# Two-pass construction of the routing index table, with paired column layout, in an AdaLN block with a mixture of experts

**Profiler page.** The page is one execution under the profiler, slowest core; times in us unless marked ns, Lnnn a source line. Parts: engine busy times, 40 slices in busy tenths (PEclk is TensorE's granted clock), DMA queues, the critical chain, the costliest instruction groups (busy, mean ns, idle before and its releaser), DMA issues.

```text
span 664.6 us, 12419 instructions
## 1 busy us (share of the span) xinstructions
PE 595.9 (90%) x4086; PEld 552.6 (83%) x4086; DVE 459.2 (69%) x1059; ACT 270.8 (41%) x481; POOL 395.2 (59%) x462
## 2 busy tenths in 40 slices
PE   4877788888847978999999999999999999999994
PEld 2666788888845556998998998998998998999994
DVE  2775777777776814777877767987668877677653
ACT  4356565665541403543443423443415243433210
POOL 5278877877858447066565557666566754562223
PEclk9899999999976677999999999999999999999997
DMA  7469122122220127247347347557348455332213
GB/s 256 148 205 331 49 95 83 59 95 73 71 95 18 3 72 239 86 78 208 74 65 209 63 74 217 112 87 215 72 70 227 81 145 141 73 60 47 24 22 37
DMA packets 54298, 72.66 MB, mean 109 GB/s; under 512 B 9048, under 2 KB 45788, under 8 KB 53984
## 3 DMA queue, kind: packets, MB, share of 16 engines
q0 software_dynamic: 17488, 31.16, 24.4%
q1 hardware_dynamic: 35920, 39.16, 17.9%
q10 hardware_dynamic: 832, 1.58, 0.7%
HBM read 47.84 MB, written 24.04 MB: 108 GB/s over the span
## 4 chain that ended last, share of the span: by engine, by line
PE 64%; DVE 11%; POOL 9%; issue 9%; ACT 3%; DMA 2%; DVEq 1%; ACTq 0%; POOLq 0%; SPq 0%
PE psum L326 19%; PE psum L328 18%; PE psum L327 18%; PE psum L947 3%; PE psum L962 3%; PE psum L846 2%; POOL rs_xy L376 2%; DVE glo L1325 2%; DMA wraw<-attn_wT 1%; ACT z L692 1%; DVE W1lo L1308 1%; DVE st_y L351 1%; DVE ghi L1323 1%; DVE ysb L1154 1%; ACT yn L733 1%
## 5 line engine op out<-in xcount | busy, mean ns | idle before, releaser
L633 POOL DMA_INDIRECT out<-yb,scur x77 | 123.8, 1608 | 146.2 <-DVE yb L1297 134.5
L775 ACT ACTIVATE g<-psum,b1c 128x512 f32<-128x512 f32 (+2 forms) x168 | 101.7, 613 | 131.2 <-PE psum L328 127.3
L326 PE MATMUL psum<-W2hi,ghi 128*128 128x256 f32 (+1 forms) x536 | 151.9, 283 | 0.9 <-DVE yu L1293 0.9
L328 PE MATMUL psum<-W2hi,glo 128*128 128x256 f32 (+1 forms) x536 | 151.5, 283 | 0.0
L327 PE MATMUL psum<-W2lo,ghi 128*128 128x256 f32 (+1 forms) x536 | 151.2, 282 | 0.0
L326 PE MATMUL psum<-hThi,W1hi 128*128 128x512 f32 (+3 forms) x336 | 119.8, 356 | 2.9 <-issue 2.9
L328 PE MATMUL psum<-hThi,W1lo 128*128 128x512 f32 (+3 forms) x336 | 117.4, 349 | 0.0
L327 PE MATMUL psum<-hTlo,W1hi 128*128 128x512 f32 (+3 forms) x336 | 117.1, 348 | 0.0
L615 POOL DMA_INDIRECT xg<-token_rows,gcur x80 | 91.5, 1144 | 40.0 <-POOL gcur L608 21.8
L1325 DVE TENSOR_TENSOR glo<-g,ghi 128x512 fp32r<-128x512 f32 (+2 forms) x168 | 100.6, 599 | 5.8
L326 PEld LDWEIGHTS psum<-W2hi,ghi 128*128 128x128 f32 (+1 forms) x536 | 101.1, 189 | 1.8 <-DVE yu L1293 1.6
(11 more groups left out here) (176 smaller groups left out, 1066.9 us busy)
## 6 DMA issues: line engine op xcount, KB each, us to landing
W1raw<-w SPq DMA_DIRECT2D x8, 1024.0 KB, 4.9
W2raw<-w SPq DMA_DIRECT2D x8, 1024.0 KB, 9.7
X<-x SPq DMA_DIRECT2D x16, 256.0 KB, 3.3
token_rows<-GB SPq DMA_DIRECT2D x16, 256.0 KB, 2.8
out<-x SPq DMA_DIRECT2D x16, 256.0 KB, 2.2
token_rows<-h SPq DMA_DIRECT2D x16, 256.0 KB, 2.6
out<-zeros SPq DMA_DIRECT2D x1, 1280.0 KB, 7.5
xg<-token_rows,gcur POOLq DMA_INDIRECT x80, 3.8
```

Source lines behind the costliest of these rows:

```text
L326: eng.matmul(dst, lh, rh, start=(i == 0), stop=False)
L328: mm = eng.matmul(dst, ll, rh, start=False, stop=(i == n - 1))
L633: pool.indirect_dma_start(out=out, out_offset=bass.IndirectOffsetOnAxis(ap=scur[:, t:t + 1].bitcast(U32), axis=0), in_=yb[:, t, :], in_off ...
L775: act.activation(g32[m % NG][:, 0:n], psum[:, m % 4, 0:n], ACT.Gelu_apprx_tanh, bias=b1c[:, e, m:m + 1]).then_inc(s_gelu, 1)
```

**Starting point.**

| what | value |
|---|---|
| time, median of 3 runs | 666.66 us (665.96 to 666.67) |
| profiled execution: time, span | 666.3 us, 664.6 us |
| TensorE matmuls, busy | 595.9 us, 90% of the span |
| VectorE busy | 459.2 us, 69% |
| GpSimd busy | 395.2 us, 59% |
| ScalarE busy | 270.8 us, 41% |
| chain that ended last, by engine | PE 64%, DVE 11%, POOL 9%, issue 9% |
| PE psum L947 (the 64 table matmuls) on that chain | 3% |

**Reference program.**

```python
# attention-like part: layer norm, four projections, a scan over the sequence, gate, output projection; x is the residual
xt = x.reshape(T, Dx)                                # T = 4096 tokens, Dx = 256
logits = xt @ Wg + bg                                # E = 8 experts
probs = jax.nn.softmax(logits, axis=-1)
gate_vals, exp_idx = jax.lax.top_k(probs, K)         # K = 2
gate_vals = gate_vals / jnp.sum(gate_vals, axis=-1, keepdims=True)
capacity = int(np.ceil(CF * T * K / E))              # 1229 slots for each expert
eidx = exp_idx.T.reshape(-1)
gv = gate_vals.T.reshape(-1)
oh = jax.nn.one_hot(eidx, E, dtype=jnp.int32)
pos = jnp.sum((jnp.cumsum(oh, axis=0) - oh) * oh, axis=-1)
keep = pos < capacity
...
buf = buf.at[eidx, pos_c].add(jnp.where(keep[:, None], xk, 0.0))     # gather of each expert's tokens
h = jax.nn.gelu(jnp.einsum('ecd,edf->ecf', buf, W1) + b1[:, None, :], approximate=True)
ye = jnp.einsum('ecf,efd->ecd', h, W2) + b2[:, None, :]              # F = 1024
...
gathered = ye[eidx, pos_c] * (gv * keep.astype(gv.dtype))[:, None]   # and back to the tokens
```

**Change tried.** The table is made in two passes. `oheq0` and `ohcp0` hold the first expert's 10 tiles for all 64 blocks; 64 matmuls of 20 columns make this part in bank 2, and its indices are computed at once. The other seven experts' 70 tiles follow in `oheq` and `ohcp`, with 64 matmuls of 140 columns into bank 4, and their indices are made by `tables()`, which VectorE runs after the split of the first two tiles of rows. The one-hot tiles are laid out so that blocks stand in pairs beside each column (a step of 2 elements instead of 8 for the matmul's operands). All multiplications by the block's number are on VectorE.

The low parts of the first weights are made by VectorE instead of GpSimd, and ScalarE makes the high parts one step earlier. The first chunk of the first expert is handled in halves of two tiles: gather, transposes, split and the first four W1 blocks. `spin` is called for 6 and 12 matmuls instead of 10, 24 and 24. The second expert's weights are loaded before the gates are stored, W2 ahead of W1, without a wait for the first gathers. GpSimd reads the indices from the tables, with no copy of them first.

```diff
--- before.py
+++ after.py
@@ -94,7 +94,9 @@
...
-        iob = sb("iob", [P, P, JC], BF16, srt)
+        PAIR = 2
+        JP = JC // PAIR
+        iob = sb("iob", [P, P, PAIR], BF16, srt)
@@ -214,9 +216,12 @@
...
-        ohlo = sb("ohlo", [P, J // JC, P, JC], BF16, sr)
-        oheq = sb("oheq", [P, J // JC, NC, JC], BF16, sr)
-        ohcp = sb("ohcp", [P, J // JC, 2, NC, JC], BF16, sr)
+        NR = NC - ET
+        ohlo = sb("ohlo", [P, J // JC, JP, P, PAIR], BF16, sr)
+        oheq0 = sb("oheq0", [P, J // PAIR, ET, PAIR], BF16, sr)
+        ohcp0 = sb("ohcp0", [P, 2, J // PAIR, ET, PAIR], BF16, sr)
+        oheq = sb("oheq", [P, J // JC, JP, NR, PAIR], BF16, sr)
+        ohcp = sb("ohcp", [P, J // JC, 2, JP, NR, PAIR], BF16, sr)
...
@@ -302,10 +307,21 @@
...
+        def in_pairs(row, a, n, width):
+            pairs = row[:, a:a + n].rearrange("p (a b) -> p a b", b=PAIR)
+            return pairs.unsqueeze(2).broadcast_to([P, n // PAIR, width, PAIR])
...
+        FIRST = 2
+        def gathered(e, o, c):
+            return 16 * (CHUNKS[c][1] * (e // 2 + 1) - (FIRST if (o, c) == (0, 0) else 0))
...
@@ -746,11 +731,13 @@
             act.wait_ge(s_rc, 13)
-            act.activation(iob[:], io[:].unsqueeze(2).broadcast_to([P, P, JC]), ACT.Copy).then_inc(s_iob, 1)
+            act.activation(iob[:], io[:].unsqueeze(2).broadcast_to([P, P, PAIR]), ACT.Copy).then_inc(s_iob, 1)
             act.wait_ge(s_dl, 1)
             act.activation(rm["ex"][:], rm["dl"][:], ACT.Exp).then_inc(s_exp, 1)
+            act.wait_ge(s_eq0, 1)
+            act.activation(ohcp0[:, 0], oheq0[:], ACT.Copy, scale=pcol[:, 0:1]).then_inc(s_p0, 1)
             for n in range(J // JC):
-                act.wait_ge(s_oh, 2 * n + 1)
+                act.wait_ge(s_eq, n + 1)
                 act.activation(ohcp[:, n, 0], oheq[:, n], ACT.Copy, scale=pcol[:, 0:1]).then_inc(s_ohp, 1)
@@ -760,6 +747,16 @@
...
                 q = NCH * e + c
+                if q == 0:
+                    act.wait_ge(s_trf, 1)
+                    for k in range(KD):
+                        act.activation(hThi[:, k, at(o, c, 0, FIRST * P)], psum[:, 6 + k, 0:FIRST * P], ACT.Copy)\
+                            .then_inc(s_thif, 1)
+                    act.wait_ge(s_tr, 1)
+                    for k in range(KD):
+                        act.activation(hThi[:, k, at(o, c, FIRST * P)], psum[:, 6 + k, FIRST * P:n], ACT.Copy)\
+                            .then_inc(s_thi, 1)
+                    return
                 act.wait_ge(s_tr, q + 1)
...
@@ -931,38 +927,56 @@
...
             pe.wait_ge(s_w1hi, 1)
-            spin(10)
+            spin(6)
             pe.wait_ge(s_ohd, 4)
...
             pe.matmul(psum[:, 1, :], onesb[:], ohf, start=True, stop=True).then_inc(s_cnt, 1)
-            spin(24)
+            spin(12)
+            first_slots = psum[:, 2, 0:2 * ET].rearrange("p (a c) -> p a c", a=2)
+            pe.wait_ge(s_p0, 1)
+            pe.wait_ge(s_j0, 1)
             for n in range(J // JC):
-                pe.wait_ge(s_oh, 2 * n + 2)
+                pe.wait_ge(s_lo, n + 1)
+                for j in range(JC):
+                    a, b = j // PAIR, j % PAIR
+                    mm = pe.matmul(first_slots, ohlo[:, n, a, :, b], ohcp0[:, :, n * JP + a, :, b],
+                                   start=(n == 0 and j == 0), stop=(n == J // JC - 1 and j == JC - 1))
+            mm.then_inc(s_slots0, 1)
+            other_slots = psum[:, 4, 0:2 * NR].rearrange("p (a c) -> p a c", a=2)
+            for n in range(J // JC):
                 pe.wait_ge(s_ohp, n + 1)
-                pe.wait_ge(s_ohj if n % 2 == 0 else s_ohj1, n // 2 + 1)
+                pe.wait_ge(s_ohj, n + 1)
                 for j in range(JC):
-                    mm = pe.matmul(psum[:, 2, 0:2 * NC], ohlo[:, n, :, j],
-                                   ohcp[:, n, :, :, j].rearrange("p a c -> p (a c)"),
+                    a, b = j // PAIR, j % PAIR
+                    mm = pe.matmul(other_slots, ohlo[:, n, a, :, b], ohcp[:, n, :, a, :, b],
                                    start=(n == 0 and j == 0), stop=(n == J // JC - 1 and j == JC - 1))
             mm.then_inc(s_slots, 1)
-            spin(24)
...
                 q = NCH * e + c
-                pe.wait_ge(s_gat[o][c], 16 * n * (e // 2 + 1))
+                pe.wait_ge(s_gat[o][c], gathered(e, o, c))
                 need(pe, s_thi, KD * q)
...
                 for k in range(KD):
-                    for i in range(n):
+                    for i in range(FIRST if q == 0 else 0, n):
                         tr = pe.transpose(psum[:, 6 + k, i * P:(i + 1) * P], xg[o][:, t0 + i, k * P:(k + 1) * P],
...
+            def first_rows():
+                pe.wait_ge(s_first, 16 * FIRST)
+                for k in range(KD):
+                    for i in range(FIRST):
+                        tr = pe.transpose(psum[:, 6 + k, i * P:(i + 1) * P], xg[0][:, i, k * P:(k + 1) * P], ident[:])
+                tr.then_inc(s_trf, 1)
@@ -983,12 +998,29 @@
...
+                def columns(dst, ms, a, b, done):
+                    product(pe, dst[:, a:b], [(W1hi[:, k, ms], W1lo[:, k, ms], hThi[:, k, at(o, c, a, b)],
+                                               hTlo[:, k, at(o, c, a, b)]) for k in range(KD)], done)
                 def full(dst, ms, w=n):
-                    product(pe, dst[:, 0:w], [(W1hi[:, k, ms], W1lo[:, k, ms], hThi[:, k, at(o, c, 0, w)], hTlo[:, k, at(o, c, 0, w)])
-                                              for k in range(KD)], s_w1ps)
+                    columns(dst, ms, 0, w, s_w1ps)
                 first, _, _ = CHUNKS[c]
-                if c != SPARE:
+                if q == 0:
+                    pe.wait_ge(s_thif, KD)
+                    pe.wait_ge(s_tlof, KD)
+                    for m in range(2):
+                        columns(psum[:, m, :], slice(m * P, (m + 1) * P), 0, FIRST * P, None)
+                    rows(e, o, c)
+                    for m in range(2, 4):
+                        columns(psum[:, m, :], slice(m * P, (m + 1) * P), 0, FIRST * P, None)
+                    pe.wait_ge(s_thi, KD)
+                    pe.wait_ge(s_tlo, KD)
+                    for m in range(4):
+                        columns(psum[:, m, :], slice(m * P, (m + 1) * P), FIRST * P, n, s_w1ps)
+                    rows(e, o, c + 1)
+                    hidden(full, range(KF // 2, KF))
+                elif c != SPARE:
                     hidden(full, range(KF // 2))
...
@@ -1112,12 +1143,25 @@
...
+            def first_weights_lo(i):
+                if i < KD:
+                    v.wait_ge(s_w1hi, i + 1)
+                    v.tensor_tensor(W1lo[:, i, :], W1raw[:, i, :], f32(W1hi[:, i, :]), ALU.subtract).then_inc(s_w1lo, 1)
+                else:
+                    i -= KD
+                    h = slice(i * KF // 2, (i + 1) * KF // 2)
+                    v.wait_ge(s_w2hi, (i + 1) * WP // 2)
+                    v.tensor_tensor(W2lo[0][:, h, :], W2raw[:, h, :], f32(W2hi[0][:, h, :]), ALU.subtract)\
+                        .then_inc(s_w2lo, WP // 2)
             def step(s, r):
...
                 if isinstance(s, int) and s == GROUPS + 1:
+                    first_weights_lo(0)
                     h2_rows(v, GROUPS - 1, r)
@@ -1194,8 +1238,16 @@
...
-            sweep(v, step)
+            for s in range(-2, 4):
+                step(s, s % 2)
+            with v.Fori(2, GROUPS // 2 - 1) as i:
+                step(2 * i, 0)
+                step(2 * i + 1, 1)
+            for s in range(GROUPS - 2, GROUPS + 2):
+                step(s, s % 2)
+            for i in range(1, 2 * KD):
+                first_weights_lo(i)
+            step(GROUPS + 2, GROUPS % 2)
@@ -1229,46 +1281,78 @@
...
             link(v.tensor_copy(hif[:], hii[:]))
-            v.tensor_tensor(col[:], hif[:], colb[:], ALU.add).then_inc(s_rv, 1)
+            link(v.tensor_tensor(col[:], hif[:], colb[:], ALU.add))
+            v.scalar_tensor_tensor(out=lof[:], in0=hif[:], scalar=-float(P), in1=pos[:], op0=ALU.mult, op1=ALU.add)\
+                .then_inc(s_rv, 1)
             chain[0] += 1
-            link(v.scalar_tensor_tensor(out=lof[:], in0=hif[:], scalar=-float(P), in1=pos[:], op0=ALU.mult,
-                                        op1=ALU.add))
             v.wait_ge(s_iob, 1)
+            v.tensor_tensor(oheq0[:], iob[:, 0:ET, :].unsqueeze(1).broadcast_to([P, J // PAIR, ET, PAIR]),
+                            in_pairs(col, 0, J, ET), ALU.is_equal).then_inc(s_eq0, 1)
+            v.wait_ge(s_rv, chain[0])
             for n in range(J // JC):
-                js = slice(n * JC, n * JC + JC)
-                v.tensor_tensor(oheq[:, n], iob[:, 0:NC, :], col[:, js].unsqueeze(1).broadcast_to([P, NC, JC]),
-                                ALU.is_equal).then_inc(s_oh, 1)
-                v.tensor_tensor(ohlo[:, n], iob[:], lof[:, js].unsqueeze(1).broadcast_to([P, P, JC]),
-                                ALU.is_equal).then_inc(s_oh, 1)
```

(160 more changed lines are left out.)

18 lines of the change are left out of this document (removed).

**Estimate beforehand.** The prediction took the serial chain before the first expert's first matmul as the bound, with TensorE nearly always busy afterwards. Starting near 239 us, 14 us earlier, gave 666.7 - 14 = 652.5 us; range 646 to 659 us.

**Outcome.** Change in run time: -3.7%.

The changed kernel takes 642.25 us (642.07 to 642.65), against 666.66 us before: a ratio of 0.9628 with a 95% interval of 0.9616 to 0.9639. That is 24.4 us less where 14 were forecast, and outside the range. The profiled execution spans 640.2 us against 664.6.

What follows compares the result with a forecast made beforehand.

Steps and rivals of the forecast that it cites:

- That an earlier start comes off the end whole: Expert stage: TensorE is busy 79.75 of 80 us, so an earlier first matmul comes off the end nearly whole.
- Selection: Before the table: two tiny VectorE instructions fall from 2.31 and 2.04 us to about 0.2 each; table matmuls begin about 214.3.
- The subtractions: First weights' low parts, moved to VectorE: they fit where VectorE waits for the last logits; no size given.
- The table matmul's price: Routing table: weight loads' step of 8 blamed for 0.29 us; pairs 0.17; passes end near 225 and 236.
- the forecast of the first expert's start: End of the serial chain: the first expert starts near 239 us, 14 us earlier than 252.95.
- Gather and split: After the first pass: about 8 us to rows at 233, then about 3 for two tiles' transposes and split.
- The halves: First expert's first chunk in two halves: costs nothing large, as later tiles arrive during the second pass.
- The other side: Table matmuls: pairs don't speed them up, two passes of 18.8 us end at 252, about 669 us; slower 0.04.

**Why the prediction was right in direction and wrong in size.**

**The main cause.** The kernel became 24.4 us faster because the first expert's first W1 matmul starts 22.1 us earlier (230.81 us instead of 252.95), and TensorE is busy for nearly all that follows. Of the 22.1 us, 14.2 are the routing table: its part for the first expert is ready after 4.6 us of matmuls, instead of the whole table after 18.8. The selection ahead of it gives 3.4 us, the gather of two tiles instead of four 2.0, their transposes and split 2.6. The table's gain needs two things, and each was undone alone. The rest of the table must be short, because the first transposes stand behind it on TensorE: with the table's operands back at a step of 8 elements the first part still took 4.8 us, but the rest took 16.5 instead of 7.4, and the kernel took 652.59 us, 10.3 more than with pairs. And the gather must start from the first part: with the pairs kept, but the first expert's indices computed only after the whole table, the kernel took 651.49 us, because the gather then waits behind the second pass instead of running beside it: 6.7 us more from the first table matmul to the first W1 matmul and 1.6 us more behind that.

**That an earlier start comes off the end whole: right.** From the first W1 matmul to the end it is 411.65 us before and 409.39 us after.

**Selection: right in mechanism.** The claim was that two tiny VectorE instructions are slow because GpSimd subtracts weights beside them. With VectorE doing that work they take 0.21 us each instead of 2.31 and 2.04; with GpSimd doing it again they took 2.29 and 2.02 us and the kernel 645.41 us, 3.2 more. The Trainium skill (SBUF — State Buffer, section "SBUF: two separate sides") says that VectorE and GpSimd share a pair of SBUF ports as an exclusive lock, which one instruction holds to its end, and that a VectorE instruction with two inputs in SBUF takes part in it; the trace agrees: the second of the two ended at 208.81 us, right behind the end of GpSimd's two subtractions (204.05 + 4.69 = 208.74). Counted from the last logits, the first table matmul comes after 10.9 us instead of 15.9: 5.0 us sooner, where 4.7 were forecast (about 4 for the two instructions; the rest had no term). It starts only 3.4 us earlier, at 215.63 us and not at 214.3, because the last logits came 1.6 us later than before (204.73 us against 203.12). The move is not shown to be the reason, as they came at 204.79 with GpSimd subtracting too. The subtractions did fit: VectorE still waited 0.28 us for these logits.

**The table matmul's price: the step that failed.** The prediction blamed the weight load for the 0.29 us of a matmul, since a contiguous load took 0.10, and guessed 0.17 us in pairs for both passes, 10.9 us each, whatever their columns. What held the old pass is the reading of the moving columns with a step of 8: it took 0.29 us for 160 columns and 0.26 for 140, while a load with the same step and a matmul of 20 columns took at most 0.08 us together. At the same granted clock of 0.50, 140 columns took 0.25 us with the step of 8 and 0.14 in pairs; with nothing but the pairs changed, one pass still and 160 columns, the old kernel took 661.46 us, 5.2 less. So the first pass, with a seventh of the columns, could not cost what the second does. It took 4.6 us, and TensorE was not even its limit: VectorE needed 4.29 us for seven eighths of `ohlo`. The second took 7.4 us. The first ended at 220.2 us, not 225; the second at 228.55, not 236. That is 7.4 of the 8.2 us by which the forecast of the first expert's start (239) missed. The Trainium skill (Advanced Engine Details and Errata, section "SBUF Cachelines") says that SBUF has lines of 16 bytes and that at least two accesses to a line are needed for full speed; the trace agrees: a step of 8 bf16 numbers is one access to each 16 bytes, and 140 columns took 0.25 us; pairs are four accesses, and they took 0.14.

**Gather and split.** From the end of the first pass to the first transposes 8 us were forecast and 8.6 measured. From there to the first W1 matmul 3 us were forecast and 2.0 measured, for two tiles instead of four. The halves, two tiles of the first chunk ahead of the other two, were thought to cost nothing large; what they bring is more than that: with the chunk handled whole the kernel took 649.04 us, and the first W1 matmul came 5.2 us later, counted from the first table matmul. The indices are also read without a copy now, which was not undone alone.

**The clock: left out.** The first W1 matmuls ran at a granted clock of 0.50 (1.2 GHz) before, behind idle stretches of TensorE of 3.4 and 2.7 us, and at 1.00 (2.4 GHz) after, behind stretches of 0.2 and 1.4 us. A 512-column matmul starts every 0.43 us in the one case and every 0.23 in the other, and about twelve ran at the lower rate: 12 x 0.20 = 2.4 us by this estimate, and 2.3 are missing from the first W1 matmul to the end. Of the kernels tried, the one whose only difference was the weights' subtraction also had 1.00 there and took 409.3 us from the first W1 matmul on; the other four had 0.50 and took 411.0 to 412.0. The kernel with the step of 8 had no such idle stretch of over 1.5 us, but ran its whole second pass at 0.50; what exactly moves the clock was not isolated, nor were the fewer `spin` matmuls. The undone parts add up to more than 24.4 us; one reason is that three of them lose the clock as well.

**The other side.** The stated way to a slower kernel, that pairs don't speed up the matmuls, was wrong twice. Pairs do, and without them the kernel still took 652.59 us, since the first pass is held by VectorE and stays short with the step of 8 as well (4.8 us).

**What to carry to other kernels.**

When a stage is held by a table of which the next stage first needs a small part, make that part first, and let its transfer run beside the rest. Before a strided matmul operand is priced, split the price into weights and moving columns: two column counts with the same step show which side it goes with. Look also at which engine sets the pace of the short form. When the start of a long TensorE stage is moved, read the granted clock of its first matmuls before and after: here about 2 us went with it, beside the earlier start.

**What was not expected of the hardware.**

A step of 16 bytes in the moving operand makes a bf16 matmul of 140 columns take 0.25 us instead of 0.14 at a granted clock of 0.50. And its pace did not follow the clock: 160 columns took 0.28 us at 1.00 as at 0.50 with this step, but 0.09 and 0.15 us in pairs, so that the step costs more when the clock is high. A weight load with the same step was slower too, or the 20 columns behind it were (one about every 0.06 us instead of 0.03), but that was hidden behind the columns of the long pass, and behind VectorE in the short one.
